# Third token group ranked one convolution step sooner, ten of its sends placed ahead of the last group's power, last rows split over two engines

**Profiler page.** One profiled execution on the slowest core, in us unless ns is written; L12 is line 12 of the kernel. 1 busy time (PEld: TensorE's weight loads), 2 busy tenths in 40 slices (PEclk: granted clock), 3 DMA queues, 4 the chain that ended last, 5 costly groups with the idle time before them and its releaser, 6 DMA issues.

```text
span 302.4 us, 5025 instructions
## 1 busy us (share of the span) xinstructions
PE 268.5 (89%) x1492; PEld 226.3 (75%) x1492; DVE 206.4 (68%) x588; ACT 123.2 (41%) x344; POOL 192.3 (64%) x265
## 2 busy tenths in 40 slices
PE   2978758999988989998698998899999999999990
PEld 2967648988887778897587787777777777777880
DVE  4599999889979989879835521144444444676585
ACT  2446735784769001567037610343333333321100
POOL 2897994848889876884677677026666666466100
PEclk9999995999999999999799999999999999999997
DMA  4996999999971120111199982529999998975897
GB/s 150 299 324 184 306 252 280 355 342 320 318 231 67 41 79 36 49 62 44 31 276 286 257 222 57 156 72 209 215 229 215 219 229 152 249 155 56 237 353 275
DMA packets 53402, 59.65 MB, mean 197 GB/s; under 512 B 6824, under 2 KB 49000, under 8 KB 53376
## 3 DMA queue, kind: packets, MB, share of 16 engines
q1 hardware_dynamic: 42368, 47.24, 53.7%
q0 software_dynamic: 7680, 8.95, 15.5%
q10 hardware_dynamic: 3328, 3.15, 3.1%
HBM read 36.83 MB, written 27.21 MB: 212 GB/s over the span
## 4 chain that ended last, share of the span: by engine, by line
PE 50%; DVE 28%; DMA 9%; issue 7%; ACT 3%; SPq 1%; ACTq 1%; DVEq 0%; POOL 0%; POOLq 0%
PE Y L1283 10%; DVE arena L812 7%; DMA expert_sum<-shared,ide 6%; PE pg L1106 5%; PE pu L1106 5%; PE Y L1301 3%; PE pd L1301 3%; DVE arena L797 3%; DVE x_sb L1013 2%; PE pm L1188 2%; DVE arena L804 2%; DVE arena L802 2%; PE Y L1094 2%; PE Y L1274 2%; PE Y L1145 2%
## 5 line engine op out<-in xcount | busy, mean ns | idle before, releaser
L408 POOL DMA_INDIRECT dispatched<-rows,dsu x64 | 63.4, 990 | 25.7 <-issue 24.2
L484 POOL DMA_INDIRECT expert_sum<-shared,ide x32 | 50.0, 1561 | 41.5 <-DVE shared L1003 32.8
L812 DVE TENSOR_REDUCE arena<-arena 128x128 f32<-128x1024 f32 x32 | 38.6, 1210 | 0.2
L1094 PE MATMUL Y<-arena 128*128 128x144 f32 x128 | 27.7, 299 | 12.1 <-DVE arena L804 11.9
L990 DVE TENSOR_TENSOR arena<-arena,Y 128x176 f32<-128x176 f32 x32 | 10.8, 338 | 35.1 <-ACT arena L710 35.1
L1094 PEld LDWEIGHTS Y<-arena 128*128 128x128 f32 x128 | 20.9, 195 | 15.5 <-issue 13.6
L703 ACT ACTIVATE arena<-Y,wn 128x128 f32<-128x128 f32 x64 | 20.0, 364 | 29.6 <-PE Y L1274 29.5
L565 ACT ACTIVATE silu<-pg 128x512 f32<-128x512 f32 x20 | 11.9, 594 | 47.4 <-PE pg L1106 47.2
L1096 PE MATMUL Y<-arena 128*128 128x144 f32 x128 | 26.7, 291 | 0.0
L1095 PE MATMUL Y<-arena 128*128 128x144 f32 x128 | 26.7, 291 | 0.0
L822 DVE TENSOR_TENSOR act<-silu,pu 128x512 f32<-128x512 f32 x20 | 13.6, 682 | 17.7 <-PE pu L1106 15.5
(11 more groups left out here) (191 smaller groups left out, 672.8 us busy)
## 6 DMA issues: line engine op xcount, KB each, us to landing
expert_sum<-zrow SPq DMA_DIRECT2D x3, 2176.0 KB, 14.5
arena<-expert_sum SPq DMA_DIRECT2D x24, 256.0 KB, 5.1
dispatched<-zrow SPq DMA_DIRECT2D x1, 4624.0 KB, 22.6
rows<-dispatched SPq DMA_DIRECT2D x32, 144.5 KB, 3.4
arena<-in_L_ffn_w_gate_dram SPq DMA_DIRECT2D x18, 176.0 KB
arena<-in_L_ffn_w_up_dram SPq DMA_DIRECT2D x18, 176.0 KB
arena<-in_L_ffn_w_down_dram SPq DMA_DIRECT2D x18, 176.0 KB
first_slots<-in_L_ffn_w_gate_dram SPq DMA_DIRECT2D x14, 176.0 KB
```

Of the source, the lines that this page charges most:

```text
L408: pool.indirect_dma_start(buf, bass.IndirectOffsetOnAxis(ap=dsu[:, t % 2, j:j + 1], axis=0), rows[:, t % 2, j // K, :], None, bounds_check ...
L484: pool.indirect_dma_start(accs[a], bass.IndirectOffsetOnAxis(ap=ide[:, e % NO:e % NO + 1], axis=0), ye(e), None, compute_op=ALU.add, bound ...
L812: dve.tensor_reduce(oT[:, g % 2, :, 2 * HD * p:2 * HD * (p + 1)].rearrange("l e (a j) -> l a e j", a=2), Z[:, p % 2].rearrange("l (a e) j ...
L1094: pe.matmul(yv[:, 0], TT[:, h, P:L], kvv[:, 0], start=True, stop=True)
```

**Timings so far.**

| what | before |
|---|---|
| median of 3 runs | 302.75 us (301.35 to 303.9) |
| the profiled execution | 304.15 us, its span 302.4 us |
| mean granted TensorE clock | 0.976 |
| TensorE waits for the last reduction | 2.84 us, until 148.03 |
| fourth group's row transposes begin on TensorE | 157.25 |
| TensorE waits for the fourth group's masks before its ranks | 1.03 us, until 164.07 |
| fourth group's sends on GpSimd | 169.01 to 189.50, after a wait of 1.47 us for VectorE's gates |
| first load of dispatched rows | 190.71 |
| first transpose of the expert loop on TensorE | 193.20, with no idle time before it |

**Reference program.**

```python
# x, ctx: (16, 128, 256) f32
x = x + tanh(g_xattn) * conv_attention(k=ctx, v=ctx, q=layernorm(x))   # causal convolution of k*v per head
x = x + tanh(g_ffn) * moe(layernorm(x))

def moe(inp):                                    # 2048 tokens of 256, E=32 experts, K=4, CAP=128
    h = w_norm * (inp * rsqrt(mean(inp * inp) + 1e-6))
    probs = softmax(h @ w_router)
    w_topk, sel = top_k(probs, 4)
    pos = rank of each (token, expert) pair among the pairs of that expert, in token order
    buf[sel, pos] = h[token]                     # pairs with pos >= 128 are dropped
    y = (silu(buf @ w_gate) * (buf @ w_up)) @ w_down            # per expert
    out[token] += w_topk * y
    sh = (silu(h @ sw_gate) * (h @ sw_up)) @ sw_down            # shared expert, all tokens
    return inp + out + sigmoid(h @ w_shared_gate) * sh
```

**Change tried.**

- The ranks and slots of the third group (t = 2) come at step p = 5 of the last convolution instead of p = 6.
- GpSimd does ten of the third group's sends (`send(2, 0)` to `send(2, 4)`) ahead of the last group's power instead of six, and six after it instead of ten.
- The fourth group's four scaled rows are split: ScalarE does two, VectorE the other two (`last_rows`). The counts that wait for the rows follow through `rows_done`.
- The second group's third down product (unit 18) writes to `pu` instead of a bank of Y, and is done in the last convolution step, ahead of the fourth group's `out_tr`, instead of behind it.
- In the fourth group VectorE does the gates right behind the slots, ahead of a product of the shared expert (`use(LATE + 3)`).

```diff
@@ -197,7 +197,7 @@
             return pm
 
         def down_out(gs, b):
-            if gs in (1, G - 1) and b >= 2:
+            if gs == G - 1 and b >= 2 or gs == 1 and b == 3:
                 return Y[:, b - 2, 0:L]
             if gs == 0 and b == GB - 1:
                 return pd[:, 0:L]
@@ -234,6 +234,9 @@
 
         def sum_of(e):
             return e % 3 if e < CLOSE else (e - CLOSE) % 2
+
+        def rows_done(t):
+            return t + 1 + (t == G - 1)
 
         def slot_of(e):
             return e % NW
@@ -403,7 +406,7 @@
                     pool.wait_ge(s["buf_init"], 16)
                     pool.wait_ge(s["dst_ready"], t + 1)
                     pool.wait_ge(s["rows_ready"], t + 1)
-                    pool.wait_ge(s["xn_ready"], t + 1)
+                    pool.wait_ge(s["xn_ready"], rows_done(t))
                 for j in range(2 * i, 2 * i + 2):
                     pool.indirect_dma_start(buf, bass.IndirectOffsetOnAxis(ap=dsu[:, t % 2, j:j + 1], axis=0),
                                             rows[:, t % 2, j // K, :], None, bounds_check=last_slot, oob_is_err=False
@@ -467,10 +470,10 @@
                         xn_low(t, p - 4)
                     if p == 7 and t:
                         send(t, 0)
-            for i in range(1, 3):
+            for i in range(1, 5):
                 send(G - 2, i)
             token_pow(G - 1)
-            for i in range(3, 8):
+            for i in range(5, 8):
                 send(G - 2, i)
             for i in range(8):
                 send(G - 1, i)
@@ -573,7 +576,7 @@
                     act_e.wait_ge(disp_sem[t - 2], 16 * GB * K)
                 if t == 0:
                     act_e.wait_ge(s["consts"], 1)
-                for b in range(GB):
+                for b in range(GB if t < G - 1 else GB // 2):
                     act_e.activation(rows[:, t % 2, b, 0:L], x_sb[:, GB * t + b], ACT.Identity,
                                            bias=nb1[:, b:b + 1], scale=rs[:, 1, b:b + 1])
                 act_e.activation(rows[:, t % 2, :, L + E], tok[:, GB * t:GB * t + GB], ACT.Copy).then_inc(s["xn_ready"], 1)
@@ -616,7 +619,7 @@
 
             def base_rows(t):
                 act_e.wait_ge(s["coef_ready"], t + 1)
-                act_e.wait_ge(s["xn_ready"], t + 1)
+                act_e.wait_ge(s["xn_ready"], rows_done(t))
                 for b in range(GB):
                     xb = x_sb[:, GB * t + b]
                     ins = act_e.activation(xb, xb, ACT.Identity, bias=bb[:, b:b + 1], scale=ba1[:, b:b + 1])
@@ -868,6 +871,14 @@
                 dve.scalar_tensor_tensor(out=nb1[:], in0=mv[:, :, 0], scalar=-1.0, in1=rs[:, 1], op0=ALU.mult, op1=ALU.mult
                                          ).then_inc(s["nb_ready"], 1)
 
+            def last_rows(t):
+                dve.wait_ge(s["nb_ready"], t + 1)
+                dve.wait_ge(disp_sem[t - 2], 16 * GB * K)
+                for b in range(GB // 2, GB):
+                    ins = dve.tensor_scalar(rows[:, t % 2, b, 0:L], x_tile(t, b), rs[:, 1, b:b + 1], nb1[:, b:b + 1],
+                                            ALU.mult, ALU.add)
+                ins.then_inc(s["xn_ready"], 1)
+
             def top(t):
                 dve.wait_ge(s["lg_ready"], t + 1)
                 if t:
@@ -959,7 +970,7 @@
                         top_masks(t)
                     if p == (5 if t else 6):
                         token_gates(t)
-                    if p == (6 if t else 7):
+                    if p == (7, 6, 5)[t]:
                         token_slots(t)
 
             t = G - 1
@@ -971,14 +982,15 @@
             token_vars(t)
             use(LATE)
             token_shift(t)
+            last_rows(t)
             use(LATE + 1)
             top(t)
             shift(t)
             top_masks(t)
             use(LATE + 2)
             token_slots(t)
+            token_gates(t)
             use(LATE + 3)
-            token_gates(t)
             last_low(t)
             for k in range(LATE + 4, UNITS_END[0]):
                 use(k)
@@ -1122,8 +1134,8 @@
                 if j < NF:
                     if k:
                         pe.wait_ge(s["act_ready"], k)
-                    if gs == 1 and j == 0:
-                        pe.wait_ge(s["down_used"], GB)
+                    if gs in (1, 2) and j == 0:
+                        pe.wait_ge(s["down_used"], GB if gs == 1 else 2 * GB - 1)
                     split_product(pu[:], gs, (NF + j) * P).then_inc(s["up_done"], 1)
 
             def down(gs, b):
@@ -1133,7 +1145,7 @@
                     pe.wait_ge(s["act_ready"], NJ * gs + NJ - 1)
                 if b >= 2 and gs == G - 1:
                     pe.wait_ge(s["e_act"], E)
-                elif b >= 2 and gs == 1:
+                elif b == 3 and gs == 1:
                     pe.wait_ge(s["y_used"], NP_ * G)
                 elif gs == 0 and b == GB - 1:
                     pe.wait_ge(s["q_evac"], GB * G)
@@ -1173,7 +1185,7 @@
                 ins.then_inc(s["oT_done"], 1)
 
             def xn_transposes(t, c):
-                pe.wait_ge(s["xn_ready"], t + 1)
+                pe.wait_ge(s["xn_ready"], rows_done(t))
                 if c and late_bank(t, c) is pm:
                     pe.wait_ge(s["xnT_f"], 2 * t + 1)
                 for b in range(GB):
@@ -1235,7 +1247,7 @@
                         xn_transposes(t, 0)
                     if UNIT_AT.get((g, p)) == 0:
                         gate_of(0)
-                    if p == 6:
+                    if p == (6 if t < G - 2 else 5):
                         rank(t)
                     if (g, p) in UNIT_AT:
                         rest_of(UNIT_AT[g, p])
@@ -1245,12 +1257,13 @@
                         xn_transposes(t, 1)
                     if (g, p) in UNIT_AT and UNIT_AT[g, p] + 1 < LATE:
                         gate_of(UNIT_AT[g, p] + 1)
+                    if (g, p) == (G - 1, NP_ - 1):
+                        unit(LATE)
                     if p == 0:
                         out_tr(t, 1)
             t = G - 1
             out_tr(t, 0)
             out_tr(t, 1)
-            unit(LATE)
             unit(LATE + 1)
             gate(2, 0)
             xn_transposes(t, 0)
```

**Predicted.** It took the fourth group's chain and TensorE's order to bound the time. Terms 1.4 + 0.9 - 0.3 gave about +2 us at most, with +1.3 us taken as likeliest: 304.0 us, range 301.7 to 306.0.

**Outcome.** The edit cost 0.51% of the run time.

The changed kernel takes 304.06 us in the median of 20 runs (302.79 to 307.09) against 302.75 us before: ratio 1.0051, 95% interval 1.0031 to 1.0072. It is slower by about half a per cent. The profiled execution took 306.67 us, its span is 304.9 us and its mean granted clock 0.966; it is one of the longer ones.

The account below looks back on a forecast made before the run.

Parts of the forecast that it names:

- The first gap: TensorE's 2.84 us wait for the last reduction: filled, transposes back and statistics come about 0.7 us sooner; the power can't use it.
- The rows: Fourth group's four scaled rows: splitting their 2.08 us gives back about 1 us; ready near 157.0, against 157.2.
- The clock: TensorE runs dry at about 153, waits 4 us; clock falls under fourth group's transposes, up product, logits: ranks 1.4 us late.
- The mis-sized term: Fourth group's gates, ahead of a product TensorE's next up product waits for: add 0.9 us; ScalarE's last 0.32 us wait goes.

**Why the prediction was right, and one term of it mis-sized.**

It forecast 304.0 us, a little slower than before, and 304.06 us was measured. Up to the expert loop the loss came about in the way forecast, but that the two agree to 0.06 us is luck. The forecast's terms added up to +2 us at most, and it took +1.3 us on the ground that the sizes may be smaller, from no row.

- **The main cause.** The change moves a down product of 2.6 us from behind the last group's transposes back into an earlier wait. TensorE then runs dry for 3.6 us ahead of the fourth group's row transposes, and its granted clock falls from 1.00 to 0.50 under the chain that follows. In a trace with 3.4 us at half clock, row transposes to ranks takes 8.39 us instead of 6.82, which is 1.57 us more. With 30 idle transposes in that wait, nothing else changed, the clock stays at 1.00 and the stretch takes 6.82 us again. With the wait filled and the order of the gates put back, the kernel took 302.74 us, ratio 0.9986 (0.9964 to 1.0007); the changed kernel on the same chip took 305.01 us, ratio 1.0059 (1.0026 to 1.0093). With the order of the gates put back and the wait left open it took 305.08 us, ratio 1.0061 (1.0022 to 1.0099), so the 30 transposes alone part these two. The Trainium skill, "TensorE: Matmul & The Clock Gate", Part 1, says that the throttled state is the default and that activity releases it, with half rate and full rate as the two levels. The traces agree on the two levels: 0.50 and 1.00, with values between only in the microsecond in which it changes.
- **The account.** From the transposes back to the expert loop it is 1.57 us for the half clock, less 0.53 us by which the rows come sooner, plus 0.21 us between ranks and expert loop: 1.25 us. That is the difference of 46.42 and 45.17 us in the traces, and 0.4% of the time. The timed ratio is 1.0051 (1.0031 to 1.0072). In the other trace of the changed kernel the half clock lasted 10 us and the difference is 2.81 us. The 1.25 us are the share of this stretch alone. From the loop's start to the end the traces of all kernels take 108.7 to 110.6 us, before 109.2 us and the changed kernel 109.4 and 110.6 us, and no run shows whether the change has a part in that.
- **The first gap pays nothing.** The forecast said that the filled wait would bring the statistics about 0.7 us forward and that the power couldn't use it. Measured from the transposes back, the statistics end at 4.49 us instead of 5.01, which is 0.5 us; the power then waits 1.06 us for GpSimd's tenth send and starts at 5.55 us instead of 5.09. In both traces of the changed kernel the chain that ended last goes through these ten sends to the power. With six sends ahead of the power again it starts at 4.57 us, and the chain up to the expert loop is 0.67 us shorter. So, in these traces, the four extra sends ahead of the power carry about half of the loss, by making TensorE's wait longer; with a wait of 2.65 us the clock fell too.
- **The rows.** The forecast had the split of the rows give back about 1 us against a power 0.6 us late, 0.2 us in all by its clock times (157.0 against 157.2), though 1 us less 0.6 us is 0.4 us. The ScalarE part fell from 2.08 to 1.09 us, the power was 0.46 us late, and the rows came 0.53 us sooner: right in kind, a little better.
- **The clock.** The forecast had the ranks 1.4 us late. They came 1.04 us late in the trace with 3.4 us at half clock and 1.89 us in the one with 10 us.
- **The mis-sized term.** The forecast added 0.9 us for the gates ahead of a product that TensorE waits for, less 0.3 us for a wait on ScalarE that would go: 0.6 us net. It measured 0.21 us (29.34 less 29.13 us from ranks to expert loop), or 0.24 us by the runs with the wait filled (29.37 less 29.13 us). The up product's wait is 0.66 to 0.69 us at full clock, and without it a wait of 0.36 to 0.39 us on ScalarE comes in its place. In the trace with 10 us of half clock it was only 0.23 us, as TensorE's work ahead of it still ran at half clock until 168 us. With the gates put back alone the kernel took 305.08 us, ratio 1.0061 (1.0022 to 1.0099).

The timed runs alone don't part every single step: with the wait filled alone, with six sends ahead, and with the product put back, the ratios are 1.0012, 1.0012 and 1.0021 with intervals of about 0.3% either way, so for those steps the account rests on one trace each. With the product put back the clock is at 1.00 under the chain and the stretch takes 45.07 us, as before, yet the kernel took 304.2 us where 302.3 to 302.7 us was expected; why stays open. How often the half clock lasts 10 us rather than 3.4 us stays open too.

**What to carry to other kernels.**

Work that fills a wait on TensorE leaves a hole where it came from. Before it is moved, look at what the engine waits for at the old place, since the clock is lost under the work that follows the wait. Here 3.4 us of half clock cost the chain 0.5 us at the old place (the statistics end at 5.01 instead of 4.49 us after the transposes back begin) and 1.57 us at the new one. And an engine that works in order makes every send that is written ahead of a critical operation part of the chain: count when the last of them ends against when that operation's input is ready.

**What the runs showed of the hardware that was not expected.**

- The same kernel came back to full clock after 3.4 us in one trace and after 10 us in another (157.8 to 168), with TensorE's busy share at 1.00 in each of those microseconds. The difference is 1.56 us at the expert loop (47.98 against 46.42 us).
- The traces reach the last group's transposes back at times up to 1.5 us apart (146.56 to 148.05), though the kernels are the same in nearly all that lies ahead of it. It goes with the half clock before that. Four traces have 3.4 us of it, near 47 us, and get there at 146.56 to 146.83; four have 6.8 us, one of them in two stretches near 22 and 49 us, and get there at 147.57 to 148.05. The changed kernel has one trace of each kind. Two profiles are better compared from a common instruction than by their spans.
